# Second expert layer: one loop of 62 slot tiles in two token halves, in place of 47 over all tokens

### What is the reference?

```python
x = x + attn_a(layernorm(x))
x = x + ffn(layernorm(x))
x = x + attn_b(layernorm(x))
x = x + ffn(layernorm(x))          # the layer that changes

def ffn(hid, gate_w, u, g, d):     # 2048 tokens of 512, 16 experts of 56
    logits = x @ gate_w.T
    vals, idx = top_k(softmax(logits), 2)
    vals = vals / sum(vals)
    h = silu(x @ g.T) * (x @ u.T)  # of each token's two experts
    out = sum over the two experts of val * (h @ d.T)
```

### Which lines change?

Run 1 gets its own plan with two parts of 1024 tokens. Each part is ranked, placed and inverted by itself, has 31 slot tiles (16 of pairs, 15 for padding) and its own stretch of `y`; one loop runs over the 62. Only the first part is placed ahead of the loop. `choose` for the other two groups comes after the first part's indices; their rank, placing and inversion stand in the loop at steps 1 to 18. The first part's 16 gathers from `y`, its adds and four of the output stores stand in the loop from about step 42 on, with a ring of four buffers of their own. The tail keeps the second part's 16 tiles. The gate and up weights are loaded after the eighth store of the normalised tiles, not after the sixteenth, and TensorE waits for the tables later. The first 20 projections alternate between two PSUM banks, the others between three. Run 0 keeps one part and 47 tiles.

```diff
+class Plan:
+
+    def __init__(self, parts):
+        self.parts = parts
+        self.tiles, self.groups, self.pairs = TILES // parts, GROUPS // parts, PAIRS // parts
+        self.part_slots = self.pairs + EXPERTS - 1
+        self.cols = self.part_slots + 1
+        self.slots = parts * self.part_slots
+        self.quads = (self.slots + QUAD - 1) // QUAD
...
+PLANS = Plan(1), Plan(2)
...
+            lane_hot = buf("lane_hot", [P, PP, P], BF16)[:, :, :]
+            tile_val = buf("tile_val", [P, PP, 2, COLS], BF16)[:, :, :, :]
+            XT = KT
+            xTs = buf("xTs", [P, XT, DM])[:, :, :]
...
+        TWO_BANKS = 0 if PARTS == 1 else 20
+        y_bank = [6 + j % 2 if j < TWO_BANKS else 5 + j % 3 for j in range(SLOTS)]
+        y_prev = [max((i for i in range(j) if y_bank[i] == y_bank[j]), default=None) for j in range(SLOTS)]
+        y_ps = [psum[:, b, :] for b in y_bank]
+
+        RANK_AT = 1
+        PLACE_AT = 10
+        PLACES = 6
+        WEIGHTS_AT = PLACE_AT + PLACES + 4
+
+        GATHER_AT, ADD_AT, OUT_AT = PART + 19, PART + 17, PART + 11
...
+            def store_out(t):
+                out_tiles = out.rearrange("(t p) n -> p t n", p=P)
+                sp.wait_ge(*at("y_added", TOPK * (t + 2)))
+                sp.dma_start(out_tiles[:, t:t + 2, :], x_sb[:, t:t + 2, :]).then_inc(s["out"], 16)
+
+            sp.dma_start(tables[:, :], dram[f"tables{run}"]).then_inc(s["tables_in"], 16)
             for t in range(TILES):
                 sp.wait_ge(*at("xn", t + 1))
                 sp.dma_start(xn_d[t * P:(t + 1) * P, :], xn_of(t)).then_inc(entry.stored[t % STORES], 16)
-            for k in range(WEIGHT_PARTS):
-                load_weights(k)
+                if PARTS > 1 and t == 2 * GT - 1:
+                    for k in range(WEIGHT_PARTS):
+                        load_weights(k)
+            if PARTS == 1:
+                for k in range(WEIGHT_PARTS):
+                    load_weights(k)
             if M is not None:
                 for k in range(2):
                     sp.wait_ge(entry.sums["out"][k], 16 * GROUPS)
@@ -905,41 +952,62 @@
             if M is not None:
                 for g in range(M_SHARES, KVB):
                     load_M(g)
-            for j in range(SLOT_TILES):
+            for j in range(SLOTS):
                 sp.wait_ge(*at("yo", j + 1))
                 sp.dma_start(y_d[j * P:(j + 1) * P, :], yo[:, j % STORES, :]).then_inc(entry.stored[j % STORES], 16)
+                if PARTS > 1 and j >= OUT_AT and (j - OUT_AT) % 4 == 0 and (j - OUT_AT) // 4 < TP // 2:
+                    store_out((j - OUT_AT) // 2)
...
+            def gather_early(n):
+
+                if n == 0:
+                    for k in range(STORES):
+                        pool.wait_ge(*stored(k, X_STORES + (PART - k + STORES - 1) // STORES))
+                if n >= TAIL_RING:
+                    pool.wait_ge(*at("y_added", n - TAIL_RING + 1))
+                gather_y(pool, raw[:, n % TAIL_RING, :], y_d[0:PART * P, :], posi, *tail_order(0, TP)[n], PART * P).then_inc(entry.tail[n % TAIL_RING], 16)
...
+            early = 0
+            for j in range(SLOTS):
+                gather_x(j)
+                if PARTS > 1 and j >= GATHER_AT:
+                    gather_early(early)
+                    early += 1
             if out is not None:
-                pool.wait_ge(*at("tr", SLOT_TILES))
+                for n in range(early, PP):
+                    gather_early(n)
+                pool.wait_ge(*at("tr", SLOTS))
                 for k in range(STORES):
-                    pool.wait_ge(*stored(k, X_STORES + Y_STORES[k]))
-                for n, (t, c) in enumerate(TAIL_ORDER):
+                    pool.wait_ge(*stored(k, X_STORES + plan.y_stores[k]))
+                for n, (t, c) in enumerate(tail_order(TILES - TP, TILES)):
                     if n >= RING:
-                        pool.wait_ge(*at("y_added", n - RING + 1))
-                    gather_y(pool, xg[:, n % RING, :], y_d, posi, t, c).then_inc(entry.ring[n % RING], 16)
+                        pool.wait_ge(*at("y_added", PP + n - RING + 1))
...
+                if PARTS > 1 and u == RANK_AT + 1:
+                    powers()
...
+            for g in range(1, GP):
                 choose(g)
-            dve.tensor_tensor(wts[:, 0, :], top[:, :, 1], top[:, :, 0], ALU.subtract).then_inc(s["dlt"], 1)
-
-            dve.wait_ge(*at("lgT", GROUPS))
-            placing()
-            indices()
-            weights()
+            if PARTS == 1:
+                differences()
+            starts(0)
+            positions(0)
+            hot_tiles()
+            hot_lanes(0, PP).then_inc(s["hot"], 1)
+            owners(0)
+            indices(0)
+            if PARTS == 1:
+                weights()
+            else:
+                for g in range(GP, GROUPS):
+                    choose(g)
+                differences()
...
+            def place_step(k):
+
+                if k == 0:
+                    starts(1)
+                elif k == 1:
+                    positions(1)
+                elif k == 2:
+                    hot_tiles()
+                elif k == 3:
+                    entry.mark(hot_lanes(0, PP // 2))
+                elif k == 4:
+                    hot_lanes(PP // 2, PP).then_inc(s["hot"], 1)
+                elif k == 5:
+                    owners(1)
+
+            def add_early(n):
+                t, c = tail_order(0, TP)[n]
+                dve.wait_ge(entry.tail[n % TAIL_RING], 16 * (n // TAIL_RING + 1))
+                if n == 0:
+                    dve.wait_ge(*at("wts", 1))
+                if c:
+                    dve.wait_ge(*at("y_added", n - 1))
+                add_y(dve, x_sb, raw[:, n % TAIL_RING, :], wts, t, c).then_inc(s["y_added"], 1)
 
             for u in range(STEPS_S):
                 if u < DOWN_CHUNKS:
                     low_down(u)
-                if u % QUAD == 2 and 0 <= u // QUAD - 1 < QUADS:
+                if u % QUAD == 2 and 0 <= u // QUAD - 1 < plan.quads:
                     product(u // QUAD - 1)
                 if u in turn_at:
                     hidden_lo(turn_at[u])
-                if 0 <= u - 10 < SLOT_TILES:
+                if 0 <= u - 10 < SLOTS:
                     result(u - 10)
+                if PARTS > 1:
+                    if 0 <= u - PLACE_AT < PLACES:
+                        place_step(u - PLACE_AT)
+                    if u == PLACE_AT + PLACES + 2:
+                        indices(1)
+                    if u == WEIGHTS_AT:
+                        weights()
+                    if 0 <= u - ADD_AT < PP:
+                        add_early(u - ADD_AT)
...
+                if g == 0:
+                    pe.wait_ge(*at("tables_in", 16))
+                else:
+                    pe.wait_ge(*at("lg", min(g, GP) if PARTS > 1 else g))
...
+                if y_prev[j] is not None:
+                    pe.wait_ge(*at("yo", y_prev[j] + 1))
...
+                if u < SLOTS:
                     slots(u)
-                if 0 <= u - 2 < SLOT_TILES:
+                if PARTS > 1:
+                    if RANK_AT <= u < RANK_AT + GP:
+                        rank(GP + u - RANK_AT)
+                    if u == PLACE_AT + PLACES:
+                        invert(1)
```

More of the change, by code:

```diff
@@ L50 @@
 SKIP = 8192.0
-TABLES = {"experts": EXPERTS, "slots": SLOT_COLS, "lanes": P, "upto": EXPERTS * EXPERTS, "row": 1, "tile": PAIRS,
-          "before": P, "ones": P, "pick": EXPERTS}
 ROUTER_COLS = P // KT
 ds = bass.ds
+class Plan:
[6 more added lines that the diff above has]
+        self.quads = (self.slots + QUAD - 1) // QUAD
+        self.uses = [(self.slots - k + RING - 1) // RING for k in range(RING)]
+        self.y_stores = [(self.slots - k + STORES - 1) // STORES for k in range(STORES)]
+        self.tables = {"experts": EXPERTS, "slots": self.cols, "lanes": P, "upto": EXPERTS * EXPERTS, "row": 1,
+                       "tile": self.pairs, "before": P, "ones": P, "pick": EXPERTS}
+RING = 8
+STORES = 4
+PLANS = Plan(1), Plan(2)
 def heads_of(step):
@@ L112, in conv_stage @@
         x_in = {g: sem(f"c_x_in{g}") for g in range(1, GROUPS)}
-        first_in = [sem(f"c_first_in{t}") for t in range(GT)]
+        first_in = entry.stored
         w_in = [sem(f"c_w_in{t}") for t in range(TAPS)]
@@ L651, in _ @@
             group(GROUPS - 1, True)
-RING = 8
-STORES = 4
-QUADS = (SLOT_TILES + QUAD - 1) // QUAD
 X_STORES = TILES // STORES
-Y_STORES = [(SLOT_TILES - k + STORES - 1) // STORES for k in range(STORES)]
-X_USES = [(SLOT_TILES - k + RING - 1) // RING for k in range(RING)]
-RING_USES = [n + PAIRS // RING for n in X_USES]
+TAIL_RING = 4
 HALF = P // 2
@@ L669, with tail_order, gather_y @@
 AHEAD_STATS = (GT * AHEAD_GROUPS[0], TILES - 2)
-TAIL_ORDER = [(t + a, c) for t in range(0, TILES, 2) for c in range(TOPK) for a in range(2)]
-def gather_y(pool, to, y_d, posi, t, c):
+def tail_order(lo, hi):
```

(182 more changed lines are left out.)

87 lines of the change are left out of this document (46 added, 41 removed).

### What does the profiler show before the change?

One profiled execution on the slowest core, in us unless ns is written; L12 is line 12 of the kernel. 1 busy time (PEld: TensorE's weight loads), 2 busy tenths in 40 slices (PEclk: granted clock), 3 DMA queues, 4 the chain that ended last, 5 costly groups with the idle time before them and its releaser, 6 DMA issues. The chain is left out here.

```text
span 1334.8 us, 19634 instructions
## 1 busy us (share of the span) xinstructions
PE 1160.6 (87%) x6442; PEld 943.6 (71%) x6442; DVE 763.6 (57%) x1407; ACT 470.9 (35%) x1212; POOL 382.0 (29%) x338
## 2 busy tenths in 40 slices
PE   6998999999977699869999999999999997389920
PEld 5887777777754489638778888888888885279910
DVE  6302656565857145458586656666566676634544
ACT  3201787787862254234231112111121112154400
POOL 3001253444520445054012213212131200055246
PEclk9999999999988889979999999999999998669965
DMA  7000021111127576454021212112121002467568
GB/s 288 0 0 32 1 80 37 42 39 39 41 100 257 166 241 210 160 166 126 23 82 40 62 32 64 33 47 63 31 63 30 26 1 106 184 217 231 175 204 261
DMA packets 57371, 133.53 MB, mean 100 GB/s; under 512 B 9800, under 2 KB 10056, under 8 KB 56145
## 3 DMA queue, kind: packets, MB, share of 16 engines
q1 hardware_dynamic: 44656, 98.98, 21.9%
q0 software_dynamic: 12640, 33.58, 8.8%
HBM read 101.06 MB, written 39.32 MB: 105 GB/s over the span
## 5 line engine op out<-in xcount | busy, mean ns | idle before, releaser
L1715 DVE SCALAR_TENSOR_TENSOR x_sb<-psum,h_small,x_sb 128x512 f32<-128x512 f32 x256 | 191.6, 749 | 15.3
L932 POOL DMA_INDIRECT f_xg<-xn,f_idx x94 | 97.8, 1040 | 182.4 <-DVE f_idx L1093 102.0
L1265 PE MATMUL psum<-f_gu,f_xT 128*128 x752 | 109.5, 293 | 0.8 <-issue 0.2
L548 POOL TENSOR_TENSOR a_prob<-a_prob,a_rsum 128x512 f32<-128x512 f32 x64 | 66.6, 1041 | 140.5 <-DVE a_rsum L478 140.0
L1265 PEld LDWEIGHTS psum<-f_gu,f_xT 128*128 128x128 f32 x752 | 99.7, 206 | 5.7 <-issue 4.3
L65 PE MATMUL psum<-h_q_hi,b_xT_hi 128*128 128x512 f32 x256 | 101.5, 396 | 1.6 <-DVE h_q_lo L82 1.6
L67 PE MATMUL psum<-h_q_hi,b_xT_lo 128*128 128x512 f32 x256 | 100.0, 391 | 0.0
L66 PE MATMUL psum<-h_q_lo,b_xT_hi 128*128 128x512 f32 x256 | 99.8, 390 | 0.0
L412 ACT ACTIVATE a_prob<-a_prob,a_shift 128x128 f32<-128x128 f32 x256 | 99.4, 398 | 0.7
L989 ACT ACTIVATE f_xT<-psum 128x512 f32<-128x512 f32 x94 | 55.9, 595 | 89.7 <-PE psum L1250 89.6
L1702 DVE TENSOR_TENSOR spare<-psum,spare 128x512 f32<-128x512 f32 x64 | 44.3, 692 | 69.5 <-PE psum L67 69.5
(11 more groups left out here) (231 smaller groups left out, 2856.7 us busy)
## 6 DMA issues: line engine op xcount, KB each, us to landing
y<-f_yo SPq DMA_DIRECT2D x94, 256.0 KB, 2.2
f_raw<-in_wB SPq DMA_DIRECT2D x80, 256.0 KB, 2.7
f_raw<-in_wpT SPq DMA_DIRECT2D x8, 1024.0 KB, 5.2
f_yo<-in_down SPq DMA_DIRECT2D x16, 512.0 KB, 4.7
f_gu<-in_gate_up SPq DMA_DIRECT2D x8, 896.0 KB, 8.3
xn<-f_xg SPq DMA_DIRECT2D x24, 256.0 KB, 3.1
out<-x_sb SPq DMA_DIRECT2D x8, 512.0 KB, 4.5
x_sb<-in_x SPq DMA_DIRECT2D x3, 1024.0 KB, 12.3
```

What stands on the lines that cost most here:

```text
L548: pool.tensor_tensor(p, p, rsum[:, u % 2, :].unsqueeze(2).broadcast_to([P, HPS, P]), ALU.mult).then_inc(s["normed"], 1)
L932: pool.indirect_dma_start(out=xg[:, j % RING, :], out_offset=None, in_=xn_d, in_offset=bass.IndirectOffsetOnAxis(ap=idx[:, j:j + 1].bitcas ...
L1265: ins = pe.matmul(gu_ps[q % 2][:, j % QUAD, :], xTs[:, j % XT, k * P:(k + 1) * P], gu[:, ds(expert[j], 1), k * PAIR:(k + 1) * PAIR].squeez ...
L1715: dve.scalar_tensor_tensor(xt, psum[:, 4 + r, :], prob[:, t % 2, r:r + 1], xt, ALU.mult, ALU.add).then_inc(s["o_added"], 1)
```

### How fast was the old version?

| what | value |
|---|---|
| median of 3 runs | 1337.24 us (1335.79 to 1341.62) |
| profiled execution, its time and its span | 1336.61 us, 1334.8 us |
| TensorE busy, share of the span | 1160.6 us, 87% |
| VectorE busy, share of the span | 763.6 us, 57% |
| copy of a projected slot tile (L1147) on VectorE | 684 ns each |
| run 1's adds of gathered rows (L685) on VectorE | 32 of 751 ns |
| run 1's inversion (L1211) on TensorE | 32 matmuls, 2.7 us |
| run 1's rank matmuls (L1202) on TensorE | 16, 1.6 us |

### Did it help?

The edit cost 0.56% of the run time.

The changed kernel takes 1344.62 us (median of 12 runs, 1340.55 to 1348.04) against 1336.63 us before in the same runs; the ratio is 1.0056, with an interval of 1.0042 to 1.0071. That is 7.5 us by the ratio (the two medians differ by 8.0). The profiled execution took 1346.57 us and its span is 1344.4 us, so its trace holds about 2 us more than the median run.

The account below looks back on a forecast made before the run. The prediction took TensorE to bound the steady loop. Its terms, 28.9 + 2 + 3 + 3 - 12 - 21.3, summed to +3.6 us, so 1341 us, range 1329 to 1351.

Parts of the forecast that it names:

- Fifteen tiles at 1.93 us on TensorE's path, 28.9 us: In the loop: fifteen more tiles, all padding, cost TensorE the same matmuls, 1.93 us each, 28.9 us added.
- Sixteen gathers leave the tail, 21.3 us: In the tail: sixteen of 32 gathers, 1.33 us each, move into the loop, 21.3 us less.
- The first gather 12 us earlier: Ahead of the loop: halved placing and two `choose` calls moved behind it, less some waiting, bring the first gather 12 us earlier.
- some waiting: Ahead of the loop: last norms wait for stores now behind the weights; no own size, taken off within the 12 us.
- VectorE's placing with two banks, 3 us of stall: In the loop: placing adds some 10 us to VectorE within six steps, with only two result banks: 3 us stall.
- 2 us of TensorE's own work: In the loop: the second rank and inversion stand in TensorE's queue, about 2 us added.
- Early gathers and output stores, 3 us: Over some 16 loop steps: they join a DMA already 0.71 busy and bring it near its limit, 3 us more.
- The rival that was named with 9 us: Last 16 loop steps: held-up result copies make each some 2.5 us, 1347 us or more; slower by over 0.5% had 0.38.
- within 0.5%: Whole kernel: time within 0.5% of the kernel before, chance 0.45; faster by more 0.17, slower by more 0.38.

### Why was the prediction nearly right and where it was short?

The main cause of the measured outcome, 7.5 us slower (ratio 1.0056), is the padding. Each half needs fifteen tiles to spare for sixteen experts, so the loop has 62 tiles in place of 47, and TensorE, which sets the pace, works a padding tile like a full one. With ten tiles fewer the kernel took 1324.68 us, 19.9 us less, so the fifteen added ones cost about 30 us. What the halving gains, 21.8 us in the tail (the gathering back of the results and their adds) and 9.7 us ahead of the first index, just pays for them. What tips it into a loss are waits that the change brought with it: 15.0 us in the loop by the trace, and a store wait that took another 7.5 us from the gain ahead of the first index.

Point by point, against a forecast of 1341 us (1329 to 1351), a gain and a loss about even:

- *Fifteen tiles at 1.93 us on TensorE's path, 28.9 us.* Right. With ten tiles fewer it came to 1.99 us each, and in the middle of the loop a quad of tiles still takes 7.75 us.
- *Sixteen gathers leave the tail, 21.3 us.* Right: it went from 56.2 to 34.4 us, 21.8 us less. (The forecast divided the time between the first and the last of 32 gathers by 32; by 31 it is 1.37 us each and 22.0 us.) With the first half's combining put back behind the loop the tail was 56.6 us again and the kernel took 1362.17 us.
- *The first gather 12 us earlier.* This term was too large. Counted from the layer's start the first index came 9.7 us earlier. Placing to indices went from 15.8 to 9.2 us, but "some waiting" of the last norms for stores behind the weights, which had no size of its own in the forecast, was 8.1 us. With the gate and up weights loaded behind all sixteen stores of the normalised tiles again, the first index came another 7.5 us earlier and the kernel took 1338.82 us, level with the kernel before (ratio 1.0002). So the moved weight load alone cost 5.8 us, three quarters of the net loss, and gained nothing that the traces show. The traces show the queue: the four stores right behind the weights took 12.9 us to land, and without the weights ahead the slowest store took 4.2 us. The Trainium skill, "DMA: Bandwidth & Descriptors", section "Queues, rings and completion order", says that on each DMA engine descriptors are consumed in ring order; by that rule, the trace agrees with its 12.9 us. By the kernel, the four norms waited for these stores only through a counter that every fourth store shares; the buffers that they overwrite were stored ahead of the weights.
- *VectorE's placing with two banks, 3 us of stall, and 2 us of TensorE's own work.* The two together were 5 us, against 6.8 us between steps 8 and 32. The second inversion was only 0.63 us of TensorE, and its rank matmuls ran ahead of the first projection. The step that failed is the reason for the stall: it does not end with the placing at step 18 of the loop (a step takes one slot tile). With two banks, the first projection of a quad waits until VectorE has split the hidden rows and copied an earlier result out, and at the switch to three banks one projection needs the bank that was just written, a wait of 1.02 us. With two banks for 11 projections only, the kernel took 1341.03 us, 3.6 us less, and steps 20 to 32 ran at the old pace, 23.2 us against 23.1 before. For steps 8 to 20 the share of the placing stays open.
- *Early gathers and output stores, 3 us.* Too small: with the early combining put back behind the loop the loop got shorter by 4.7 us by the medians, 9.4 us in one trace. The rival that was named with 9 us, late gathers holding up VectorE's in-order adds and so the result copies, was at work: VectorE waited 8.8 us on four early gathers, as the waits of the changed kernel between 1262 and 1312 show (us in total, times, longest):

```profile
DVE x_sb L697 <- DMA f_raw<-y,f_posi: 8.8, 4, 3.6
...
POOL f_raw L690 <- PE psum L1390: 5.3, 1, 5.3
```

The second row is the fifth early gather. Its ring has four buffers, so it has to wait for the first add, which VectorE began at 1269.31; the gather follows at 1270.82, though the row names TensorE. From there GpSimd issues a gather every 1.30 us and needs two a step, 2.6 us, where TensorE needs 1.93. Whether its pace or the slower landings of the transfers cost more was not separated.

The sum was 3.6 us and the measured loss 7.5. Three mis-sized terms more than cover the 3.9 us between them: 2.3 us at the start, 1.8 us at the result banks and, in the crowded end, 1.7 us by the medians and more by every trace. Part of the closeness is luck: in the traces the layer itself got 12.7 us longer (the crowded end is 5.2 us over its term there), but it started 3.2 us earlier, for a reason that stays open, and the profiled execution was 2 us slower than the median one. The forecast time holds to 0.3%, but the likeliest class was "within 0.5%" and the measured 0.56% lies just on the other side of that line.

### What carries over to other kernels?

When work is split so that a tail can overlap a loop, count what the split adds to the loop's own bound first: here every part brings its own padding tiles at full price, and 30 us of them outweigh a tail that shrinks by 22. Look then at what the move puts ahead of something that others wait for: a load issued early from a queue that also carries small stores delays the stores, and one 8 us wait on such a store cost more than the early load gained.

### What was not expected of the hardware?

A gather whose tile holds no token costs GpSimd as much as a full one. With the first half's combining put back behind the loop, the loop's last six gathers moved 0.00 MB together, and GpSimd's timeline of that kernel has it busy 1.00 us for each, as long as for a gather of the changed kernel's tail (1.00 us at 1314.24; its sixteen moved 3.72 MB between 1314 and 1336):

```profile
1271.80 1.00 POOL L974 DMA_INDIRECT f_xg<-xn,f_idx  x1 [0.81 <-PE psum L1382]
...
1275.55 1.00 POOL L974 DMA_INDIRECT f_xg<-xn,f_idx  x1 [0.80 <-PE psum L1382]
```

And stores issued by SyncE land later while GpSimd's gathers move data. Between 1268 and 1300 a result store took 4.4 us to landing (median) in the changed kernel, beside the early gathers and three output stores, and 2.0 us with the early combining behind the loop. The output stores alone do not explain it: between 1255 and 1266, with four early gathers and no output store yet, it took 6.1 us; without early gathers, between 1255 and 1268, 4.0 us. The Trainium skill, "DMA: Bandwidth & Descriptors", section "Issuing engines are not separate DMA queues", says that transfers started by different engines run on the same sixteen DMA engines and interleave. These landing times agree with that.
